# A two-layer decoder on eight cores: who spreads B, who multiplies by C, and in which order the five engines work

## The chip, the cores and the metric

One Trainium2 chip runs the same program on 8 cores. Each core has a matrix engine (TensorE, PE in the profile; PEld is its loading of weights), VectorE (DVE), ScalarE (ACT), GpSimd (POOL) and SyncE (SP), which here issues every DMA. The metric is the device time of the slowest core in microseconds, the median of several executions.

## The reference, cut to what matters

Each of 4 sequences has 256 tokens of 256 channels. Two cores share a sequence: each computes the output rows of one half, and both carry the 128 tokens of history that the state space scan needs. Layer 0 is a selective state space block, an attention-like softmax over Gram scores, and a mixture of experts. Layer 1 is a gated linear recurrence (HGRN), a thresholded adjacency row added to the rows, and a second mixture. A normalization stands behind each. The part that the change touches is the state space block:

```
hidden = silu(conv(x W_in) + bias)                   # 512 channels e
dt, B, C = split(hidden W_x)                         # 128, 16 and 16 wide
dts = softplus(dt W_dt + b_dt)                       # log(1 + exp(z))
dA  = exp(dts * A)          A = -exp(A_log)          # 16 states n
dBu = dts * B * hidden
state = dA * state + dBu    (a scan over the tokens)
y[e] = sum over n of state[e, n] * C[n]
out = (y + hidden * D) * silu(gate) W_out
```

## The kernel before, in words

**Units.** A core works on two units of 128 tokens: HIST (the half before, zeros on the first core of a pair) and OWN. Channels lie on partitions: a state of one unit is a tile of 128 partitions by 512 (4 channel blocks `t` by 128 tokens `l`).

**Startup.** SyncE loads in parts (`load_parts`, L469); engines wait for a whole part. `hid` is the input projection on TensorE, ScalarE and VectorE do the convolution (L837, L1060), a Silu makes `hs` (L847). Step `pre 1` of a unit is the product for dt and for B and C (`bc`); `pre 2` is `z` (bias product L684, main product L687) and `cT`, a transpose that makes C a column for each token; softplus of z is |z|, Exp(-|z|), Ln(1 + .) on ScalarE (L858, L860, L863) and max(z, 0) plus that on VectorE (L1076). `du = dts * hs` follows (L1081).

**B and C.** `spread_b` on SyncE stores B to DRAM (L474) and reads it back in 4 parts of 4 states, each row broadcast to all partitions (L479). C of a unit multiplies after the transpose, where a token is a partition: it is a scalar for each partition.

**One state of the scan.** POOL multiplies `dbu = du * B[n]` (L548) in a ring of 4; for OWN it also adds the carried end of HIST (L553), and it copies the ends of HIST's states (L528). ScalarE makes `dA` by four Exp of 128 x 127 into a ring of two PSUM banks (L891). VectorE scans (L1131) into `st`, a ring of 4. TensorE turns it by four transposes into one of two `h_bank`s (L573, `h_full`). Then either ScalarE scales the bank by C into `hc` (L902) and TensorE adds it to `y_bank` with an identity product (L746), or VectorE accumulates it in `acc` (L1146). VEC_STATES says which states take the second way: 9 of HIST, 7 of OWN. At JOIN `y_bank` is added to `acc` (L1151). A state's slot in `st` is free for the state four later when `h_full` is there.

**Orders.** Each of four engines has its own in-order list, the strings of ORDER: a letter takes the next step of a chain (p, q the starts of HIST and OWN, s scan, e sums, g gates, a adjacency, 0 and 1 the rest for HIST and OWN). An engine does nothing for a step that is not its own. BANK says which PSUM bank each use takes; during the scan only three `work` banks are free for all else, and a claim waits until the bank's last use is read. WARM puts products of zeros (L584, L739) ahead of a claim, to keep TensorE at work; one is two passes in the profile. Until the scan ends (L1131) VectorE interleaves HIST's layer 0 (rows `out`, attention `xat0`, mixture steps G, U, T, D of 352 columns) with OWN's scan. The ten rounds of top-k (L1090, L1093, two halves each) make the adjacency threshold and fill gaps.

**Order around the start.** TensorE: hid, qk, `pre 1` of HIST, z, ten WARM products and cT, `pre 1` of OWN, z and cT of OWN, the skip product (L729), then the scan's transposes, later `sim` (L704), gate of HIST, kv, gram. ScalarE: Softplus of HIST, the copies of dt and bc of OWN, dA of states 0 and 1, |z| and Exp of OWN, dA of states 2 and 3.

Of the kernel before, what the change touches and what calls it, by code (L numbers as in the profile page):

```python
# [34 lines left out]
KEEP_STEP = N - 4  # L35
B_PARTS = 4
# [54 lines left out]
assert all(ACT_STATES[g][-1] < JOIN[g] for g in UNITS)  # L91


def chains():

    pre = [("hid", u, k) for u in UNITS for k in HID[u]] + [("conv", HIST, k) for k in HID[HIST]]
    pre += [("pre", HIST, k) for k in range(4)]
# [8 lines left out]
    def layer0(u):  # L106
# [12 lines left out]
        "ppppqaqppppqpqqssssassseesese0esseesgesaseesseseeassgs0asse00aease100e0ess0seaasee0es0eeaasa0ae00as0",  # L119
        "sseea0aes0aaqsaea0s0s00010110010110a0010a00a1111101ea11ae1111111111011a11p1100011a1111110e1111111111",  # L120
        "1111111",
    ],
    "dve": [
        "pppppspqqpepppssssesseeseaeqqsaseeqsqeseaessseeasesegesss0s0seese00s0s0s0eese00es0eses0s000sees0ees0",
        "eseg0e1aa0a010110a010a101010101aaa01a0a1101a1110a1a110111a111a011aaa1a10saaa1110010a1111111111111111",
        "1111111",
    ],
    "act": [
        "ppqpppqppsapqppqssqssesseeseeseseseaqseess0sseseesasgseasees0se00ss1ee0sa0seges00esa0eea0ses00ease0a",
        "s0e0ses0a00a00100110001ea1110010a100s11011111111a0a11111a1a1111100110011aa0a111a1111e111111a111a1a11",  # L130
        "1a11aae",
    ],
    "pool": [
        "saassesspsasaasass00sss1peaeesssseesspessaaespspsspaqsas00sp01g0seasss00e0000sss1000aa1e0pqa01e11100",
        "0a0ee01ae0eee11e0e0a1aea1p1a1qe1aee1q11a11e001e0q10e010110111a01pa0e111a11111111se1111e011e111e11111",
        "1ga010q",
    ],
}
BANK = [int(c) for c in "726105476252012111022002002230427647543721075475362030747641202502516227643761241"]
# [5 lines left out]
    ('G0_0', 1): 1,  # L145
    ('T0_2', 0): 2,
    ('cT', 0): 10,
    ('cT', 1): 4,
    ('dt', 0): 3,
    ('hid0', 0): 17,  # L150
    ('hid1', 0): 3,
    ('scan', 0, 10): 2,
    ('scan', 0, 11): 2,
    ('scan', 0, 12): 5,
    ('scan', 0, 2): 1,
    ('scan', 0, 4): 3,
    ('scan', 1, 1): 1,
    ('scan', 1, 3): 4,
    ('scan', 1, 6): 2,
    ('sim', 0): 5,  # L160
    ('ss', 1): 7,
    ('x5T', 1): 14,
    ('z', 1): 1,
# [3 lines left out]
def steps(engine):  # L167
# [6 lines left out]
    ("adj", 0): ["qk"], ("adj", 1): ["sim"], ("kv", 0): ["kv"], ("kv", 1): ["gram"], ("adj", ROUNDS + 4): ["adjT"],  # L174
# [22 lines left out]
def decoder(nc, d, b_dram, out):  # L197
    pe_order, dve_order, act_order, pool_order = (steps(engine) for engine in ("pe", "dve", "act", "pool"))
    with ExitStack() as ctx:
# [20 lines left out]
        HID0, HID1, HID2, CTX, SSM, GATE, IDENT, ROWS, FFN0 = range(9)  # L220
# [3 lines left out]
        load_w_in(0, L, HID0)  # L224
        load_w_in(L, E, HID1)

        channel = load("channel", [P, ET * (KC + N + 2) + HT], d["channel"], HID1)
# [76 lines left out]
        hc = sb("hc", [P, HC_RING, E])  # L304
        acc = sb("acc", [P, 2, E])
# [58 lines left out]
        def bank(name):  # L364
# [14 lines left out]
        names = """warmth_ready ones_ready consts_ready who_ready a_exp a_ready gam_tanh conv0 hs_ready z_abs exp_ready sp_ready du_ready  # L379
            dA_ready dbu_ready scan_done h_full hc_done hc_used acc_done carry_ready carried dA_cleared  # L380
# [53 lines left out]
        sum_at = {key: i + 1 for i, key in enumerate(sums)}  # L434
        last_sum = {g: max(sum_at[key] for key in sums if key[0] == g) for g in UNITS}

        def state_read(i):

            g, n = divmod(i, N)
            if n in ACT_STATES[g]:  # L440
                return s["hc_done"], hc_at[g, n]
            return s["acc_done"], sum_at[g, n]


        def scan_over(i):
# [19 lines left out]
        def _(sp):  # L465
# [5 lines left out]
            def spread_b(u):  # L471

                sp.wait_ge(*read("bc", u))
                sp.dma_start(b_dram[u], b_t[0:N, u * P:(u + 1) * P]).then_inc(s["b_stored"], 16)  # L474
                sp.wait_ge(s["b_stored"], 16 * (u + 1))
                for i in range(B_PARTS):
                    n = N // B_PARTS
                    src = b_dram[u, i * n:(i + 1) * n, :].partition_broadcast(P)
                    sp.dma_start(b_rows[:, u, i * n:(i + 1) * n, :], src).then_inc(b_loaded[u][i], 16)  # L479
# [6 lines left out]
            sp.wait_ge(s["h_full"], 2 * N)  # L486
# [6 lines left out]
        def _(pool):  # L493
# [16 lines left out]
            for u in UNITS:  # L510
                gp.memset(top2[u][:], -1.0)
                gp.memset(h_tok[0][u][:, F0.total:F0.k_tiles * P], 0.0)
            pool.wait_ge(loaded[IDENT], part_size[IDENT])
            for t in range(ET):
# [3 lines left out]
            for stage, u, k in pool_order:  # L518
                if stage == "scan" and k < N:
# [3 lines left out]
                    if k % (N // B_PARTS) == 0:  # L523
                        pool.wait_ge(b_loaded[u][k // (N // B_PARTS)], 16)
# [15 lines left out]
                    if u == HIST and k == KEEP_STEP:  # L540
# [774 lines left out]
```

## Time and profile before

| | us |
|---|---|
| median of 3 runs | 163.43 (162.69 to 180.65) |
| the profiled execution's own time | 164.93 |
| its span, core 7, the slowest | 163.1 |
| spans of the eight cores | 159.2 to 163.1 |
| busy: PE, DVE, ACT, POOL | 147.1, 124.3, 85.0, 56.7 |

The span runs from the first to the last instruction of a core; 1.8 us of the time lie around it. Busy PE includes the WARM products. The rows used are those of core 7 unless said otherwise. The granted clock is TensorE's, 1.00 being 2.4 GHz.

### The profile page before, as it was taken

How to read it: one execution, taken by the hardware profiler on the slowest of the kernel's cores; microseconds unless marked ns; L12 is line 12 of the kernel's file. 1: busy time of each engine (PE TensorE's matmuls, PEld its weight loads, DVE VectorE, ACT ScalarE, POOL GpSimd, SP SyncE). 2: the span in 40 equal slices, each digit the busy share in tenths (PEclk: the TensorE clock that was granted, in tenths of full speed). 3: DMA queues.
4: the chain of work that ended last, by engine and by line, in shares of the span. 5: the costliest groups of instructions: out<-in, count | busy, mean ns of one | idle time of the engine just before them, and what ended most of it. 6: DMA issues, size and time to landing. Idle time of an engine off the chain costs nothing.

```text
span 163.1 us, 2547 instructions; the slowest of 8 cores (159.2 to 163.1 us)
## 1 busy us (share of the span) xinstructions
PE 147.1 (90%) x794; PEld 109.7 (67%) x794; DVE 124.3 (76%) x298; ACT 85.0 (52%) x228; POOL 56.7 (35%) x100
## 2 busy tenths in 40 slices
PE   7979999998989987879699999899999897699980
PEld 7968989864565675556356768676688797534860
DVE  0049135999999999999999999999999795526512
ACT  3036849999999999968683231223421321021400
POOL 1002139995898899749300011100200101200001
PEclk9999999999999999999999999999999999959999
DMA  2891088399999800000000899200000000000000
GB/s 65 172 314 41 26 141 287 67 220 252 306 317 371 322 8 0 0 0 2 2 0 6 249 296 301 118 0 0 6 0 0 0 4 0 0 0 0 0 0 32
DMA packets 8414, 16.02 MB, mean 98 GB/s; under 512 B 1009, under 2 KB 4945, under 8 KB 8018
## 3 DMA queue, kind: packets, MB, share of 16 engines
q1 hardware_dynamic: 8402, 15.87, 33.2%
q8 instruction: 6, 0.10, 0.3%
q14 instruction: 6, 0.05, 0.1%
HBM read 15.72 MB, written 0.15 MB: 97 GB/s over the span
## 4 chain that ended last, share of the span: by engine, by line
PE 41%; DVE 23%; issue 18%; POOL 9%; DMA 5%; SPq 1%; ACT 1%; DVEq 0%; POOLq 0%
PE work L602 9%; DVE scan_space L1131 7%; POOL scan_space L548 6%; PE h_bank L602 6%; DMA xT<-in_xT 5%; PE dA L602 5%; PE dA L643 4%; PE h_bank L573 3%; DVE bst L951 2%; PE h_bank L584 2%; PE y_bank L746 2%; DVE acc L1146 2%; PE work L584 1%; SPq L469 1%; PE y_bank L602 1%
## 5 line engine op out<-in xcount | busy, mean ns | idle before, releaser
L548 POOL TENSOR_TENSOR scan_space<-du,scan_space 128x512 f32<-128x512 f32 x32 | 40.5, 1269 | 6.9 <-DMA scan_space<-b_dram 6.3
L1131 DVE TENSOR_TENSOR_SCAN scan_space<-dA,scan_space 128x512 f32<-128x512 f32 x32 | 38.2, 1212 | 3.9 <-ACT dA L891 3.9
L891 ACT ACTIVATE dA<-dts,a_neg 128x127 f32<-128x127 f32 x128 | 38.9, 356 | 0.8 <-DVE scan_space L1131 0.6
L504 POOL TENSOR_TENSOR roots<-variances,mhalf 128x1 f32<-128x1 f32 x11 | 6.1, 553 | 67.1 <-DVE variances L964 60.1
L573 PEld LDWEIGHTS h_bank<-ident,scan_space 128*128 128x128 f32 x128 | 14.6, 141 | 10.2 <-issue 6.0
L573 PE MATMUL h_bank<-ident,scan_space 128*128 128x128 f32 x128 | 19.0, 276 | 1.3 <-DVE scan_space L1131 0.7
L746 PE MATMUL y_bank<-hc,ident 128*128 128x512 f32 x32 | 16.2, 593 | 0.0
L902 ACT ACTIVATE hc<-h_bank,c_cols 128x512 f32<-128x512 f32 x16 | 10.8, 672 | 0.0
L1146 DVE SCALAR_TENSOR_TENSOR acc<-h_bank,c_cols,acc 128x512 f32<-128x512 f32 x14 | 10.3, 733 | 0.0
L1060 DVE SCALAR_TENSOR_TENSOR cv<-y_bank,channel,cv 128x127 f32<-128x127 f32 (+2 forms) x6 | 1.6, 339 | 10.4 <-ACT cv L837 10.4
L584 PE MATMUL work<-warmth 128*128 128x128 f32 x72 | 9.3, 276 | 0.0
L584 PEld LDWEIGHTS work<-warmth 128*128 128x128 f32 x72 | 8.7, 192 | 0.3 <-issue 0.2
L584 PE MATMUL y_bank<-warmth 128*128 128x128 f32 x38 | 7.4, 377 | 1.0 <-POOL warmth L506 1.0
L584 PEld LDWEIGHTS y_bank<-warmth 128*128 128x128 f32 x38 | 7.2, 289 | 1.0 <-POOL warmth L506 1.0
L1090 DVE MAX8 m<-wk 128x8 f32<-128x256 f32 x18 | 7.5, 419 | 0.0
L796 ACT ACTIVATE h_t<-work 128x384 f32<-128x384 f32 (+2 forms) x7 | 3.3, 473 | 7.2 <-PE work L573 7.2
L739 PEld LDWEIGHTS h_bank<-warmth 128*128 128x128 f32 x40 | 5.3, 191 | 2.5 <-issue 1.3
L739 PE MATMUL h_bank<-warmth 128*128 128x128 f32 x40 | 6.0, 280 | 0.9 <-ACT hc L902 0.9
L602 PE MATMUL work<-wu,xsT 128*128 128x352 f32 x20 | 6.7, 459 | 0.0
L796 ACT ACTIVATE xsT<-work 128x256 f32<-128x256 f32 x4 | 1.5, 384 | 9.8 <-PE work L573 9.6
L1093 DVE MATCH_REPLACE8 wk<-m,wk 128x256 f32<-128x256 f32 x16 | 6.5, 409 | 0.0
L643 PE MATMUL work<-wd,h_t 128*128 128x256 f32 x28 | 6.5, 379 | 0.0
(285 smaller groups left out, 290.5 us busy)
## 6 DMA issues: line engine op xcount, KB each, us to landing
scan_space<-b_dram SPq DMA_DIRECT2D x8, 256.0 KB, 5.7
wu<-in_wu SPq DMA_DIRECT2D x5, 352.0 KB, 10.1
wd<-in_wd SPq DMA_DIRECT2D x4, 384.0 KB, 11.4
wg<-in_wg SPq DMA_DIRECT2D x4, 352.0 KB, 10.2
scan_space<-in_wg SPq DMA_DIRECT2D x1, 1280.0 KB, 8.3
scan_space<-in_wu SPq DMA_DIRECT2D x1, 1280.0 KB, 12.2
scan_space<-in_wd SPq DMA_DIRECT2D x1, 1280.0 KB, 15.0
w_in<-in_w_in SPq DMA_DIRECT2D x2, 256.0 KB, 5.2
```

The lines of the kernel that those rows point to most:

```text
L548: gp.tensor_tensor(tile, du[:, u], b_rows[:, u, k:k + 1, :].to_broadcast([P, ET, P]), ALU.mult).then_inc(s["dbu_ready"], 1)
L573: return nc.tensor.transpose(dst, src, ident[:, :])
L584: mm(work[i][:, 0:P], warmth[:, :], warmth[:, :], start=True, stop=True)
L602: last = mm(t[:, col:col + width], lhs(c), rhs(c), start=(c == 0), stop=(c == depth - 1))
L643: last = mm(t[:, 0:H], h_t[lay][u][:, i, :], w[:, j, :], start=(i == 0), stop=(i == f.k_tiles - 1))
L739: mm(h_bank[i % H_BANKS][:, 0:P], warmth[:, :], warmth[:, :], start=True, stop=True)
L746: last = mm(y_bank[:, :], ident[:, :], hc[:, (hc_at[u, k] - 1) % HC_RING, :], start=False, stop=(k == ACT_STATES[u][-1]))
L891: last = A(dA[i % DA_RING][:, t, 1:P], dts[:, u, t, 1:P], ACT.Exp, scale=a_neg[:, t, k:k + 1])
L902: A(hc[:, (at - 1) % HC_RING, :], h_bank[(u * N + n) % H_BANKS][:, :], ACT.Copy, scale=c_cols[:, u, n:n + 1]).then_inc(s["hc_done"], 1)
L1090: kept[lt] = mark(V.max(out=m8[:, lt, :], in_=src[:, lt, :]))
L1131: V.tensor_tensor_scan(st[:, i % ST_RING].rearrange("p t l -> p (t l)"), dA[i % DA_RING].rearrange("p t l -> p (t l)"), dbu[:, i % DBU_RIN ...
L1146: V.scalar_tensor_tensor(out=acc[:, u], in0=h, scalar=cn, in1=acc[:, u], op0=ALU.mult, op1=ALU.add).then_inc(s["acc_done"], 1)
```

## The change

It does six things. (1) TensorE spreads the B rows of HIST's states 0 to 2 (`bb`: three products of a broadcast column of the identity with `b_t`), and VectorE multiplies them with `du` straight from PSUM; POOL starts at state 3, and the DMA parts of B are cut at 3, 5, 8, 12. (2) HIST's softplus goes by min(z, 20), Exp, Ln, and a max with z; the min is VectorE's. OWN keeps |z|. (3) For five OWN states (1, 4, 7, 10, 13) POOL multiplies `st` by a spread row of C in place, and TensorE adds it to `y_bank` by four products with half the identity; these states are not turned. C rows come by DMA from DRAM, and the stored rows are twice as many. (4) VEC_STATES has 8 of HIST and 4 of OWN; ScalarE has 8 and 7 (7 and 9 before). (5) `channel` is its own part and is loaded ahead of the second half of `w_in`. (6) ORDER, BANK and WARM are new. Among the new orders: TensorE does the gate product of HIST and `bb` ahead of HIST's z, then cT without WARM products, `pre 1` of OWN (3 WARM products ahead of bc), `sim`, the skip product, and then z of OWN; ScalarE does qk, Silu of OWN and the Tanh of HIST's gate ahead of the softplus, and the copy of `sim` ahead of the first dA; gram moves behind HIST's scan, the gate of OWN ahead of OWN's state 8 on VectorE; HIST's mixture step G1 takes bank work1, last used by x2T, where before it took work0, just used by U0; and in the queue of TensorE the products of state 12 now stand between G1 and U1.

```diff
+SOFTPLUS_LINEAR = 20.0
+FRONT = 3
+B_CUTS = {HIST: (FRONT, FRONT + 2, 8, 12, N), OWN: (0, 4, 8, 12, N)}
-VEC_STATES = {HIST: (1, 3, 5, 7, 9, 11, 13, 14, 15), OWN: (1, 4, 7, 10, 13, 14, 15)}
-ACT_STATES = {g: [n for n in range(N) if n not in VEC_STATES[g]] for g in UNITS}
+VEC_STATES = {HIST: (1, 3, 5, 8, 11, 13, 14, 15), OWN: (3, 11, 14, 15)}
+C_STATES = {HIST: (), OWN: (1, 4, 7, 10, 13)}
+ACT_STATES = {g: [n for n in range(N) if n not in VEC_STATES[g] + C_STATES[g]] for g in UNITS}
...
-    ('G0_0', 1): 1,
-    ('T0_2', 0): 2,
-    ('cT', 0): 10,
-    ('hid0', 0): 17,
-    ('hid1', 0): 3,
-    ('x5T', 1): 14,
+    ('T0_0', 1): 1,
+    ('bc', 1): 3,
+    ('hid0', 0): 18,
+    ('hid1', 0): 6,
+    ('scan', 0, 2): 7,
+    ('scan', 0, 6): 6,
+    ('x5T', 1): 16,
...
             def spread_b(u):
-                sp.dma_start(b_dram[u], b_t[0:N, u * P:(u + 1) * P]).then_inc(s["b_stored"], 16)
+                sp.dma_start(b_dram[u], b_t[0:2 * N, u * P:(u + 1) * P]).then_inc(s["b_stored"], 16)
...
+                if C_STATES[u]:
+                    at = C_STATES[u][0]
+                    src = b_dram[u, N + at:N + C_STATES[u][-1] + 1:C_STEP, :].partition_broadcast(P)
+                    sp.dma_start(c_rows[:, :, :], src).then_inc(s["c_loaded"], 16)
...
         @block.gpsimd
+                if stage == "sum" and k in C_STATES[u]:
+                    i = u * N + k
+                    if k == C_STATES[u][0]:
+                        pool.wait_ge(s["c_loaded"], 16)
+                    pool.wait_ge(s["scan_done"], i + 1)
+                    at = C_AT[u, k] - 1
+                    gp.tensor_tensor(st[:, i % ST_RING], st[:, i % ST_RING], c_rows[:, at:at + 1, :].to_broadcast([P, ET, P]),
+                                     ALU.mult).then_inc(s["hp_ready"], 1)
...
         @block.tensor
+                if stage == "bb" and k == 0:
+                    t = claim("bb", u)
+                    pe.wait_ge(loaded[IDENT], part_size[IDENT])
+                    pe.wait_ge(*read("bc", u))
+                    for n in range(FRONT):
+                        last = mm(t[:, n * P:(n + 1) * P], ident[0:2 * N, n:n + 1].to_broadcast([2 * N, P]),
+                                  b_t[:, u * P:(u + 1) * P], start=True, stop=True)
+                    fill(last, "bb", u)
...
+                if stage == "sum" and k in C_STATES[u]:
+                    pe.wait_ge(s["hp_ready"], C_AT[u, k])
+                    for e in range(ET):
+                        last = mm(y_bank[:, e * P:(e + 1) * P], st[:, (u * N + k) % ST_RING, e, :], half_ident[:, :], start=False,
+                                  stop=(k == last_y[u] and e == ET - 1))
+                    last.then_inc(s["hp_used"], 1)
...
         @block.vector
                 if stage == "pre" and k == 2 and u == HIST:
+                    dve.wait_ge(*full("z", u))
+                    V.tensor_scalar(za[:, u].rearrange("p t l -> p (t l)"), work_bank("z", u)[:, :], SOFTPLUS_LINEAR, None,
+                                    ALU.min).then_inc(s["z_limited"], 1)
...
+                if stage == "bb" and k > 0:
+                    dve.wait_ge(s["du_ready"], 1)
+                    dve.wait_ge(*full("bb", u))
+                    rows_b = work_bank("bb", u)[:, (k - 1) * P:k * P].unsqueeze(1).to_broadcast([P, ET, P])
+                    last = V.tensor_tensor(dbu[:, (k - 1) % DBU_RING], du[:, u], rows_b, ALU.mult)
...
                         if i >= ST_RING:
-                            dve.wait_ge(s["h_full"], i - ST_RING + 1)
+                            before = divmod(i - ST_RING, N)
+                            if before in C_AT:
+                                dve.wait_ge(s["hp_used"], C_AT[before])
+                            else:
+                                dve.wait_ge(s["h_full"], turned_at[before])
```

## Rows read from the trace of the kernel before

**Rows 1.** Busy time of each stretch: us, PE, PEld, DVE, ACT, POOL busy (instructions), PEclk

```profile
28.88:53.54 24.66, 23.32 (x134) 15.73 (x132) 24.39 (x27) 24.39 (x72) 21.80 (x37) 1.00 0.90 262
53.54:80.10 26.56, 22.35 (x114) 14.77 (x112) 25.92 (x49) 23.70 (x71) 20.98 (x32) 1.00 0.12 43
80.10:104.50 24.40, 24.05 (x114) 17.32 (x114) 23.48 (x59) 8.34 (x22) 1.64 (x3) 1.00 0.53 163
104.50:126.20 21.70, 21.36 (x92) 15.54 (x91) 20.69 (x74) 6.22 (x14) 1.47 (x3) 1.00 0.00 1
```

**Rows 2.** Waits of TensorE from 75 to 127: line, waited for, us, times, longest

```profile
PE work L602 <- DVE h_tok L1043: 1.3, 1, 1.3
```

**Rows 3.** Timeline of the start: start us, us, engine line, tile, [idle before, releaser]

```profile
18.19 1.16 PE L687 MATMUL y_bank<-dt,w_dt 128*128 128x128 f32 x8
19.18 2.40 PE L584 MATMUL h_bank<-warmth 128*128 128x128 f32 x20
22.14 0.69 DVE L1081 TENSOR_TENSOR du<-dts,hs 128x512 f32<-128x512 f32 x1
23.07 4.95 POOL L548 TENSOR_TENSOR scan_space<-du,scan_space 128x512 f32<-128x512 f32 x4 [6.28 <-DMA scan_space<-b_dram]
24.04 2.38 ACT L891 ACTIVATE dA<-dts,a_neg 128x127 f32<-128x127 f32 x8
25.30 2.39 DVE L1131 TENSOR_TENSOR_SCAN scan_space<-dA,scan_space 128x512 f32<-128x512 f32 x2 [2.47 <-ACT dA L891]
27.42 1.16 PE L729 MATMUL y_bank<-skip_diag,hs 128*128 128x128 f32 x8
28.88 2.39 DVE L1131 TENSOR_TENSOR_SCAN scan_space<-dA,scan_space 128x512 f32<-128x512 f32 x2 [1.20 <-ACT dA L891]
```

**Rows 4.** Timeline, the steps that the new orders move

```profile
30.72 1.13 PE L704 MATMUL work<-qk 64*128 64x256 f32 x4
39.24 0.58 ACT L796 ACTIVATE sim<-work 128x512 f32<-128x512 f32 x1
41.25 1.98 PE L602 MATMUL work<-w_in,xT 128*128 128x512 f32 x4
49.99 1.28 ACT L842 ACT_TABLE_LOAD   x1
52.23 0.68 DVE L1155 SCALAR_TENSOR_TENSOR sg<-sg,work 128x512 f32<-128x512 f32 x1
```

**Rows 5.** The page's groups of C's two ways: busy us, mean ns of one

```profile
L902 ACT ACTIVATE hc<-h_bank,c_cols 128x512 f32<-128x512 f32 x16 | 10.8, 672 | 0.0
L1146 DVE SCALAR_TENSOR_TENSOR acc<-h_bank,c_cols,acc 128x512 f32<-128x512 f32 x14 | 10.3, 733 | 0.0
```

**Rows 6.** Timeline: a copy of two columns beside a POOL product, and alone

```profile
78.07 0.95 DVE L992 COPY top<-t 128x2 f32<-128x2 f32 x1
109.72 0.17 DVE L992 COPY top<-t 128x2 f32<-128x2 f32 x1
```

**Rows 7.** Chain that ended last, in order of time: TensorE once it is solid

```profile
80.24 1.42 PE work L602 x4
81.67 0.86 PE y_bank L746 x2
82.52 0.44 PE h_bank L573 x4
```

**Rows 8.** Timeline: state 12 of OWN on VectorE, and U1 of HIST on TensorE

```profile
80.02 1.22 DVE L1131 TENSOR_TENSOR_SCAN scan_space<-dA,scan_space 128x512 f32<-128x512 f32 x1
82.80 1.35 PE L602 MATMUL work<-wu,xsT 128*128 128x352 f32 x4
```

**Rows 9.** Timeline of the last mixture's first product, core 7, then core 1

```profile
142.41 3.02 PE L602 MATMUL y_bank<-scan_space,xsT 128*128 128x512 f32 x4
141.32 1.96 PE L602 MATMUL y_bank<-scan_space,xsT 128*128 128x512 f32 x4
```

**Rows 10.** The page's granted TensorE clock in 40 slices of 4.08 us, tenths

```profile
PEclk9999999999999999999999999999999999959999
```

More of the change, by code:

```diff
@@ L137 @@
     ],
 }
-BANK = [int(c) for c in "726105476252012111022002002230427647543721075475362030747641202502516227643761241"]
+BANK = [int(c) for c in "2605463762305101221100112010261276302704135772317601270142165414064503632740647254"]
 WARM = {
     ('G0_0', 0): 2,
-    ('G0_0', 1): 1,
-    ('T0_2', 0): 2,
-    ('cT', 0): 10,
-    ('cT', 1): 4,
-    ('dt', 0): 3,
-    ('hid0', 0): 17,
-    ('hid1', 0): 3,
[L152 to L160, printed above, removed]
+    ('T0_0', 1): 1,
+    ('adjT', 0): 1,
+    ('bc', 1): 3,
+    ('cT', 1): 2,
+    ('gram', 0): 4,
+    ('hid0', 0): 18,
+    ('hid1', 0): 6,
+    ('hig', 1): 1,
+    ('logit1', 1): 3,
+    ('mamba', 0): 1,
+    ('scan', 0, 1): 4,
+    ('scan', 0, 12): 1,
+    ('scan', 0, 15): 2,
+    ('scan', 0, 2): 7,
+    ('scan', 0, 3): 2,
+    ('scan', 0, 4): 2,
+    ('scan', 0, 5): 1,
+    ('scan', 0, 6): 6,
+    ('scan', 0, 8): 4,
+    ('scan', 0, 9): 5,
+    ('scan', 1, 12): 1,
+    ('scan', 1, 6): 1,
@@ L218, in load_w_in @@
             loads.append((w_in[:, :, lo:hi], d["w_in"][:, :, lo:hi], part))
[L220 removed]
+        HID0, CHAN, HID1, HID2, CTX, SSM, GATE, IDENT, ROWS, FFN0 = range(10)
         HGRN, FFN1 = FFN0 + F0.chunks, FFN0 + F0.chunks + 1
@@ L224, in decoder @@
         load_w_in(0, L, HID0)
+        channel = load("channel", [P, ET * (KC + N + 2) + HT], d["channel"], CHAN)
         load_w_in(L, E, HID1)
-        channel = load("channel", [P, ET * (KC + N + 2) + HT], d["channel"], HID1)
         loads.append((xT[:, :, P:L], d["xT"][:, :, P:L], HID2))
@@ L434, in decoder @@
         sum_at = {key: i + 1 for i, key in enumerate(sums)}
+        last_y = {g: max(ACT_STATES[g] + list(C_STATES[g])) for g in UNITS}
         last_sum = {g: max(sum_at[key] for key in sums if key[0] == g) for g in UNITS}
         def state_read(i):
-            g, n = divmod(i, N)
+            g, n = turned[i]
             if n in ACT_STATES[g]:
@@ L485, in _ @@
             load_parts(range(FFN0, FFN1))
-            sp.wait_ge(s["h_full"], 2 * N)
+            sp.wait_ge(s["h_full"], len(turned))
+            if C_AT:
+                sp.wait_ge(s["hp_used"], len(C_AT))
             load_parts((FFN1,))
@@ L730, in _ @@
                            start=(e == 0), stop=False)
-                if stage == "scan" and 0 < k <= N:
+                if stage == "scan" and 0 < k <= N and k - 1 not in C_STATES[u]:
                     i = u * N + k - 1
-                    if i >= H_BANKS:
-                        pe.wait_ge(*state_read(i - H_BANKS))
-                    elif before_scan[H0 + i]:
-                        pe.wait_ge(work_read[H0 + i], before_scan[H0 + i])
+                    at = turned_at[u, k - 1] - 1
+                    if at >= H_BANKS:
+                        pe.wait_ge(*state_read(at - H_BANKS))
+                    elif before_scan[H0 + at]:
+                        pe.wait_ge(work_read[H0 + at], before_scan[H0 + at])
                     for _ in range(WARM.get((stage, u, k), 0)):
-                        mm(h_bank[i % H_BANKS][:, 0:P], warmth[:, :], warmth[:, :], start=True, stop=True)
+                        mm(h_bank[at % H_BANKS][:, 0:P], warmth[:, :], warmth[:, :], start=True, stop=True)
                     pe.wait_ge(s["scan_done"], i + 1)
                     for e in range(ET):
-                        last = transpose(h_bank[i % H_BANKS][:, e * P:(e + 1) * P], st[:, i % ST_RING, e, :])
+                        last = transpose(h_bank[at % H_BANKS][:, e * P:(e + 1) * P], st[:, i % ST_RING, e, :])
                     last.then_inc(s["h_full"], 1)
+                if stage == "sum" and k in C_STATES[u]:
[4 more added lines that the diff above has]
+                    last.then_inc(s["hp_used"], 1)
                 if stage == "sum" and k in ACT_STATES[u]:
@@ L1123, in _ @@
                         dve.wait_ge(s["dA_ready"], i + 1)
-                        dve.wait_ge(s["dbu_ready"], i + 1)
+                        if i == FRONT - 1:
+                            dve.wait_ge(*read("bb", HIST))
+                        elif i < FRONT:
+                            dve.wait_ge(s["front_ready"], i + 1)
+                        else:
+                            dve.wait_ge(s["dbu_ready"], i + 1 - FRONT)
                         if u == OWN:
```

108 lines of the change are left out of this document (64 added, 44 removed).

## The prediction

> **What bounds the kernel now.** I read the table of busy time by stage first. From 28.88 to 53.54 (HIST's scan) VectorE is busy 24.39 of 24.66 us and ScalarE as much; from there to 80.10 (OWN's scan up to state 11) VectorE 25.92 of 26.56, TensorE only 22.35 with its WARM products in it; from 80.10 to 126.20 TensorE 45.41 of 46.10 [rows 1]. Idle time ahead of VectorE's scans stands at the start alone, 2.47 and 1.20 us for ScalarE's dA [rows 3]. The view of waits has TensorE waiting 1.3 us for VectorE's weighting of U0, where its solid stretch begins [rows 2, 7]. So there are four parts: a start set by a chain of latencies, VectorE's list up to about 80, TensorE's list to 126, and a serial tail. A microsecond off VectorE's list counts only if TensorE can then begin, or do without waiting, work that it has to do anyway.
>
> What released the first scan is the point for step (1) of the change. `du` was there at 22.83 (22.14 + 0.69) and POOL began at 23.07, so the round trip of B cost at most 0.24 us; POOL's first product (a quarter of 4.95, 1.24) ended near 24.3, and the scan began at 25.30 because dA, started at 24.04, came last [rows 3]. ScalarE had put OWN's copies of dt and bc ahead of it. The spread by TensorE removes a wait that was not last. What is last next is again dA, so the orders decide.
>
> **The start, by orders.** HIST's z ended at 19.35 (18.19 + 1.16). Ahead of it there now stand the gate product, 1.98 us [rows 4], and three spread products, six passes at 2.40/20 = 0.12, so 0.7; TensorE had no room for them there, so z ends 2.6 us later, allowing for their overlap. The min on VectorE stands for the |z| on ScalarE: no trace shows it; VectorE's pass of the same size from PSUM is 0.73 [rows 5], ScalarE's copy 0.58 [rows 4], so between 0 and +0.2 with the changed handover, and a gain is excluded as ScalarE has the same Exp and Ln behind it. Before dA of state 0 ScalarE waits for OWN's bc and for `sim`: relative to before, z +2.6, the 20 passes ahead of cT gone -2.4 [rows 3], six ahead of bc +0.7, `sim` +1.1 on TensorE and +0.6 on ScalarE [rows 4]: dA starts 2.6 us later, the first scan at 27.9. `du` at about 25.6, two products from PSUM on VectorE (bounds: 0.69 as `du`, 0.73 as an accumulation), 27.0: covered by that wait. The third scan waited 1.20 us at 28.88 for ScalarE, which did |z| and Exp of OWN in between [rows 3]; z of OWN now has `sim` and the skip product (1.16) ahead of it: 2.6 - 2.4 + 0.7 + 1.1 + 1.2 = **+3.2 us** for the third scan. The third spread product fills a hole ahead of it. Bounds: 0, if the waits overlap where I add them, to +3.6. I take the sum, because each term is a row on one in-order queue. The earlier `channel` gives nothing on core 7, where the second half of xT comes last; the gate's Tanh and the load of the table ahead of the softplus fit into ScalarE's wait for z.
>
> **HIST's scan.** VectorE loses one accumulation, 0.73 [rows 5], and the gate's product, 0.68, which moved into the start's idle time [rows 4]: **-1.4**. ScalarE is as full, and would hold it: it loses the table load 1.28, the gate's Tanh and the copy of `sim` (0.58 each), and that of gram, and gains one scaling, 0.67. So it makes room. If it did not, the 1.4 would stay a wait for dA. In TensorE's list there are 14 and 12 passes of zeros ahead of the transposes of states 1 and 5, 1.7 and 1.4 us; they lie beside scans of 1.21 and cost nothing while `h_full` isn't what VectorE's sum waits for.
>
> **OWN's scan up to U0.** Of VectorE's accumulations of states 1, 4 and 7 one (state 3) is left: -1.47; the gate of OWN is now inside: +0.68. POOL gets its five C products of 1.24 [rows 3] and is busy some 25 us in a stretch of 26 (20.98 before, rows 1), four of the five falling there. It runs up to four states ahead, so its queue should hold, with the chances below. But a tiny VectorE copy took 0.95 us beside a POOL product and 0.17 alone [rows 6]. Bounds for more such holds: 0 to 1.6 (two of them); I take +0.5, near the lower end, since there are only a handful of such tiny instructions. Sum **-0.3**. The Trainium skill (GPSIMD Engine Reference, 1. Specifications) says that POOL's SBUF interfaces are shared with VectorE, with contention from VectorE instructions in a two-port mode or with two SBUF inputs; by that rule the five products in place are not free for VectorE, though scans and accumulations, which read one side from PSUM, would not be held. By that rule, the trace agrees for the copy of [rows 6].
>
> So VectorE reaches U0 3.2 - 1.4 - 0.3 = **+1.5 us** later than before.
>
> **TensorE's solid part.** Before, G1 waited for the bank of U0 until 80.24. It now has its own, so G1 and a scaling's addition go into the idle time before; what holds TensorE is the transpose of state 12, put ahead of U1. State 12's scan ended at 81.24 [rows 8]; 81.24 + 1.5 + 0.44 (four transposes, rows 7) = 83.2 against U1's 82.80: the lag shrinks from 1.5 to **+0.4**, a gain of 1.1. Behind U1 the lists are alike but for one: before, three sets of transposes, an addition and T0; now an addition, two sets and the four products of C of state 13, which are eight passes as in the skip product (1.16 alone, 0.88 in the flow): +0.4. WARM loses two products, -0.4. **+0.4** stays at 126.2. VectorE's list of OWN is shorter by 1.4 from U0 to `out 2`, and nothing comes of it there: TensorE's own list is the bound (45.41 of 46.10).
>
> **The tail.** Core 7's first product of the last mixture took 3.02 us where core 1's took 1.96 [rows 9], and the granted clock falls to about half, from 2.4 towards 1.2 GHz, in the slice of 142.7 to 146.8 [rows 10]; that is 1.06 us, and with a part of it for the product behind I estimate 1.7. Ahead of it, TensorE ran WARM products and then stood still for a while. There are two more WARM products ahead of x5T, 0.5 us of cover. Between -1.7 and +0.2 (nothing gained, and the two of them in the way): I take the middle, **-0.9**.
>
> **Sum.** +3.2 - 1.4 - 0.3 - 1.1 + 0.4 - 0.4 - 0.9 = -0.5. The profiled execution took 164.93, so 164.4 for one like it; the median was 163.43, 1.5 below, so **162.9**. The 5 C products add no time on VectorE; if POOL's cover were gone each would cost 1.24 there.
>
> **Rivals.**
> *(A) The start costs nothing, the rest stays.* The hole between states 1 and 2 is already there, and du, dA and z may overlap in ways that I add up. If the third scan came at its old time, VectorE would reach U0 1.7 us earlier, TensorE U1 2.8 us earlier: 162.9 - 3.2 = 159.7. For it: VectorE has less work everywhere behind. Against it: gate and spread stand on TensorE in one queue with z [rows 3, 4]. Chance 0.22.
> *(B) A new wait at four scans of OWN, slower than before.* The scans of states 5, 8, 11 and 14 reuse slots whose freeing is now scan, POOL 1.24, and TensorE's four products 0.88, instead of four transposes, 0.44, and TensorE may have a mixture product of 1.42 in front [rows 5, 7]. That is 3.6 us after the scan; three scans and one sum give 4.4. It decides as soon as POOL comes to the C product more than 0.8 us late, as when its queue stands at a root (`xat0`) ahead. Then 1 to 1.3 us at each of four: +4 to +5, 167. For it: POOL's 25 of 26 us. Against it: VectorE has rows of HIST between the scans. Chance 0.15.
> *(C) The change doesn't do what it says at the start:* if the table of Silu lacks Tanh, the gate's Tanh brings a further load of 1.28 [rows 4] in front of the softplus, and z's lateness covers most of it: +0 to +1.3, 163.5. Chance 0.08.
> The forecast has 0.55.
>
> **Numbers.** This kernel's measurement tells some 2% (3.3 us: below 160.2, above 166.7) from no change. The forecast's own spread (start 0 to +3.6, holds 0 to 1.6, tail 0 to -1.7) is 161 to 165.5. The range 159.7 to 166.2 takes in (A) and (C) and leaves out (B) and a little of the far ends. Faster: (A)'s better half and more, 0.2 with what the tail adds; slower: (B) and a little, 0.15; within 2%: 0.65.
>
> **What would show it.** First scan near 27.9 and third near 32.1 on a core whose xT comes as late as core 7's; z of HIST ending near 22. `du` ahead of dA: the DMA of B no wait of any engine. HIST's scan stretch near 23.3 us. G1 of HIST issued before U0's weighting ends; TensorE's next wait one for the scan of state 12. POOL over 90% busy in OWN's scan, without VectorE waiting for it. The last mixture's first product below 3.02 us. Wrong if the third scan starts before 30 (then A), or if VectorE's scans show waits for TensorE's C products at states 5, 8, 11, 14 (then B).

## The result, and the profile after

The changed kernel took **166.69 us** (median of 4, 165.81 to 167.33), the kernel before beside it 163.9. The ratio is 1.0206, 95% interval 1.0162 to 1.025: slower, by 1.6 to 2.5%. One of before's four executions, 180.65 us, fell in a slower state of the chip; the ratio leaves it out and goes by the other three, whose median is 163.43. The forecast was 162.9 with a range up to 166.2, so both the size and the sign were wrong.

The view of the cores stands first, because the cores do not end alike:

```profile
core: us from the first to the last instruction, mean granted TensorE clock
core 0: 165.3 us, clock 0.985
core 1: 163.7 us, clock 0.997
core 2: 165.3 us, clock 0.985
core 7: 163.8 us, clock 0.998
```

The cores start their work at different moments, since their input arrives at different times. So I count from the end of HIST's Silu on each core (14.8 on core 7 before, 14.5 on core 0 after) to a few instructions that both kernels have. The next table, worked out from the timelines, has before's core 7 and 1 and after's 7 and 0. Core 7 of after had no fall of TensorE's clock; core 7 of before had its fall in the tail [rows 9, 10], and so had cores 0, 4 and 5 of before, while cores 1, 2, 3 and 6 ended at 144.4 to 144.5. The "second row" is the last `row` that the attention step (`xat0`) of a unit writes. A core is called undisturbed up to a milestone when it had no fall of the clock before it.

| us after HIST's Silu | before, 7 | before, 1 | after, 7 | after, 0 |
|---|---|---|---|---|
| first scan | 10.5 | 10.4 | 12.8 | 12.8 |
| third scan | 14.0 | 14.0 | 16.7 | 16.7 |
| HIST's `out 2` ends | 40.5 | 40.4 | 43.2 | 43.2 |
| second row of HIST | 56.2 | 56.2 | 59.5 | 59.5 |
| OWN's `out 2` ends | 75.5 | 75.5 | 78.3 | 79.3 |
| second row of OWN | 89.1 | 89.0 | 92.5 | 93.6 |
| last norm before the last mixture | 126.1 | 126.0 | 129.2 | 130.3 |
| end | 146.1 | 144.4 | 147.5 | 148.6 |

**The start is late by 2.7 us at the third scan, and that never comes back.** On an undisturbed core the end is 3.1 us late, so all the rest nets to 0.4. The rows on core 0 are these (timeline of TensorE, then of VectorE; start, us, engine, line, what; L720 is `bb`, the spread of B):

```profile
16.67 1.98 PE L638 MATMUL y_bank<-w_in,xT 128*128 128x512 f32 x4
18.59 0.93 PE L720 MATMUL h_bank<-b_t,ident 32*128 32x128 f32 x6
20.34 1.16 PE L732 MATMUL work<-dt,w_dt 128*128 128x128 f32 x8
...
21.53 0.69 DVE L1124 TENSOR_SCALAR za<-work 128x512 f32<-128x512 f32 x1 [1.52 <-PE work L732]
24.40 0.69 DVE L1143 TENSOR_TENSOR du<-dts,hs 128x512 f32<-128x512 f32 x1
25.12 1.28 DVE L1149 TENSOR_TENSOR scan_space<-du,h_bank 128x512 f32<-128x512 f32 x2
27.27 1.23 DVE L1212 TENSOR_TENSOR_SCAN scan_space<-dA,scan_space 128x512 f32<-128x512 f32 x1 [0.86 <-ACT dA L947]
31.20 1.23 DVE L1212 TENSOR_TENSOR_SCAN scan_space<-dA,scan_space 128x512 f32<-128x512 f32 x1 [0.99 <-ACT dA L947]
```

The gate and the spread stand in front of z, and both scans still wait for ScalarE's dA, as in [rows 3]. The products of B are ready (26.4) before dA is: what the spread by TensorE takes away was not last, and isn't now.

**The stretches.** Busy time of core 7 in stretches that answer to [rows 1] (columns: PE, PEld, DVE, ACT, POOL busy with their instructions, granted clock, DMA). The first two end at the same instructions as in [rows 1], but the second starts at the end of HIST's `out 2`, where that of before starts 1.8 us ahead of it, at the last scan. The ends of the last two, 106.7 and 129.0, match those of before only to about half a us:

```profile
30.87:55.53 24.66, 23.16 (x145) 17.02 (x144) 23.34 (x26) 23.38 (x72) 21.84 (x35) 1.00 0.95 238
57.30:83.40 26.10, 23.46 (x124) 16.39 (x122) 24.74 (x46) 23.01 (x67) 22.97 (x33) 1.00 0.17 58
83.40:106.70 23.30, 21.76 (x104) 15.96 (x104) 22.47 (x59) 8.31 (x21) 3.87 (x6) 1.00 0.55 170
106.70:129.00 22.30, 22.11 (x97) 16.23 (x98) 20.88 (x74) 6.14 (x14) 1.65 (x4) 1.00 0.00 1
```

HIST's scan is as long as before, 24.66, with VectorE busy 1.05 us less in it. Its waits there are the following (us in total, times, longest). The 1.0 us for dA is the one ahead of the third scan, where the stretch begins, so 0.2 of that line lies inside it, as in before; the two waits for `h_bank` are new:

```profile
DVE scan_space L1212 <- ACT dA L947: 1.2, 2, 1.0
DVE acc L1224 <- PE h_bank L609: 0.6, 1, 0.6
DVE acc L1227 <- PE h_bank L609: 0.4, 1, 0.4
```

U0's weighting and U1 on core 7, in the order of time (VectorE, then TensorE):

```profile
82.84 0.58 DVE L1099 SCALAR_TENSOR_TENSOR h_tok<-h_tok,quad,work 128x352 f32<-128x352 f32 x1
84.70 0.63 PE L609 MATMUL h_bank<-ident,scan_space 128*128 128x128 f32 x4 [2.00 <-DVE scan_space L1212]
85.16 1.35 PE L638 MATMUL work<-wu,xsT 128*128 128x352 f32 x4
```

U0 ends at 83.42, 69.3 us after the Silu, where before had 65.3 (80.10 less 14.84): 4.0 late. U1 starts 71.0 after it, where before had 68.0 (82.80): 3.0 late. From U0's end to OWN's second row VectorE is busy 22.47 of 23.30 and TensorE 21.76: TensorE is not solid there. TensorE's longest wait in that stretch is the one above, for the scan of state 12:

```profile
PE h_bank L609 <- DVE scan_space L1212: 2.2, 2, 2.0
```

**The fall of the clock has moved.** Core 0 (stretches of 82 to 90, columns as above) stood still for 2.0 us within 82 to 86, waiting for the scan of OWN's state 12, and then ran at 0.50, 1.2 GHz instead of 2.4:

```profile
82.00:84.00 2.00, 1.04 (x10) 0.80 (x8) 1.96 (x3) 0.26 (x1) 1.86 (x3) 1.00 0.00 0
84.00:86.00 2.00, 0.97 (x5) 1.00 (x6) 2.00 (x3) 1.08 (x4) 0.87 (x2) 0.81 0.02 4
86.00:88.00 2.00, 2.00 (x4) 1.09 (x4) 2.00 (x3) 1.90 (x6) 1.27 (x1) 0.50 0.00 0
```

Cores 0 and 2 have it and are 1.1 us later from there on. Core 7 stood still as long and kept 1.00. This fall is not in every execution: in two of the changed kernel's four, which took 165.81 and 166.17 us, the longest core spans were 163.9 and 164.4 and no core's mean granted clock was below 0.993. These two are above before's 163.43 as well, so the fall adds to the loss and is not the whole of it.

The fall in the tail, which four of before's eight cores had, is on none of the changed kernel's eight, nor on any core in the profiled runs of the four experiments. The last mixture's first product on core 7 is the second row here, 1.96 where [rows 9] has 3.02. TensorE stood 0.7 and 0.6 us shortly ahead of that product in before, and 0.2 us once here (both on core 7; core 1 of before had the waits of 0.7 and 0.6 too, and no fall):

```profile
139.74 3.40 PE L620 MATMUL h_bank<-warmth 128*128 128x128 f32 x29
144.83 1.96 PE L638 MATMUL work<-scan_space,xsT 128*128 128x512 f32 x4
```

The slowest core, by sum: input 0.4 earlier (Silu at 14.5 for 14.8), third scan +2.7, all of the middle +0.4, mid fall +1.1, tail fall -1.7: **+2.1** (161.0 to 163.1 on the cores' own clocks, +2.2 in the spans of 163.1 and 165.3). The medians are further apart, 3.3 (166.69 and 163.43), because before's profiled execution was 1.5 above its median and the changed kernel's 0.5 above its own; what made these executions differ, the profiles do not show.

### The profile page after: what moved, and what is told of

It is laid out like the page before. It is cut to its first block, busy times and chain, and to the rows that moved or that the text cites. A ratio compares the mean times of both kernels' runs of the same rounds, so it can differ in the third digit from the quotient of the medians.

```text
span 165.3 us, 2637 instructions; the slowest of 8 cores (163.1 to 165.3 us)
## 1 busy us (share of the span) xinstructions
PE 151.4 (92%) x842; PEld 116.4 (70%) x842; DVE 125.7 (76%) x298; ACT 84.0 (51%) x226; POOL 60.1 (36%) x103
## 4 chain that ended last, share of the span: by engine, by line
PE 47%; DVE 25%; issue 16%; ACT 9%; POOL 1%; POOLq 0%; DVEq 0%; ACTq 0%
PE work L638 9%; PE work L620 5%; DVE scan_space L1212 5%; ACT dA L947 5%; PE h_bank L679 4%; PE h_bank L609 4%; PE dA L638 4%; PE y_bank L799 3%; PE h_bank L785 3%; PE h_bank L638 2%; DVE bst L1007 2%; DVE h_tok L1099 2%; PE y_bank L638 2%; PE work L609 2%; DVE wk L1165 2%
## 5 line engine op out<-in xcount | busy, mean ns | idle before, releaser
L575 POOL TENSOR_TENSOR scan_space<-du,scan_space 128x512 f32<-128x512 f32 x29 | 36.9, 1273 | 9.7 <-DVE du L1143 9.6
L609 PEld LDWEIGHTS h_bank<-ident,scan_space 128*128 128x128 f32 x108 | 12.8, 142 | 7.2 <-issue 5.5
L679 PE MATMUL h_bank<-wd,h_t 128*128 128x256 f32 x56 | 12.9, 379 | 0.0
L785 PEld LDWEIGHTS h_bank<-warmth 128*128 128x128 f32 x72 | 9.2, 191 | 3.3 <-issue 1.4
L785 PE MATMUL h_bank<-warmth 128*128 128x128 f32 x72 | 10.5, 282 | 0.9 <-ACT hc L958 0.8
L679 PEld LDWEIGHTS h_bank<-wd,h_t 128*128 128x128 f32 x56 | 10.2, 190 | 1.2
L1116 DVE SCALAR_TENSOR_TENSOR cv<-work,channel,cv 128x128 f32<-128x128 f32 (+3 forms) x12 | 3.3, 340 | 9.9 <-ACT cv L890 9.9
L638 PE MATMUL work<-wu,xsT 128*128 128x352 f32 x28 | 10.6, 507 | 0.0
L638 PEld LDWEIGHTS work<-wu,xsT 128*128 128x128 f32 x28 | 5.6, 211 | 2.7 <-issue 0.8
L638 PE MATMUL work<-wg,xsT 128*128 128x352 f32 (+1 forms) x20 | 6.9, 466 | 0.1
L588 POOL TENSOR_TENSOR scan_space<-scan_space,c_rows 128x512 f32<-128x512 f32 x5 | 6.4, 1273 | 1.1 <-DVE scan_space L1212 1.1
## 6 DMA issues: line engine op xcount, KB each, us to landing
scan_space<-in_wu SPq DMA_DIRECT2D x1, 1280.0 KB, 12.2
```

Of the source, the lines that this page charges most:

```text
L609: return nc.tensor.transpose(dst, src, ident[:, :])
L638: last = mm(t[:, col:col + width], lhs(c), rhs(c), start=(c == 0), stop=(c == depth - 1))
L679: last = mm(t[:, 0:H], h_t[lay][u][:, i, :], w[:, j, :], start=(i == 0), stop=(i == f.k_tiles - 1))
L785: mm(h_bank[at % H_BANKS][:, 0:P], warmth[:, :], warmth[:, :], start=True, stop=True)
```

## The experiments

Four kernels ran on one chip beside before (163.22 in that group), three timed rounds each. What is said of cores is read from the one profiled execution of each kernel. Two falls are marked: the *middle* one just shown, and a *late* one between 96 and 118 us, at a granted clock of 0.81 to 0.87, which the profiled run of after did not have and all four of these had on some cores.

### Orders of the start put back (e1_start)

The gate product of HIST goes back behind the transposes of state 9 and `sim` behind those of state 1, ScalarE's and VectorE's steps with them; the banks of these uses change too. The list of TensorE and the WARM entry are shown, the rest is left out:

```diff
-        "ppppppqqappgpqpqasqssssssseesesseeeaseesseseseseesaasesa01s0ee0ssea0s0ase0gseaa0s00eeaaepsaee000aass",
+        "ppppppqqapppqpqsqsssasssseesesseeeasgeesseseseseesaasesa01s0ee0ssea0s0ase0gseaa0s00eeaaepsaee000aass",
...
-    ('bc', 1): 3,
+    ('cT', 0): 6,
```

> The changed kernel with the start's orders as they were before (HIST's gate product behind the transposes of state 9, sim behind those of state 1, ScalarE's and VectorE's gate steps and ScalarE's copy of sim back behind the scans, no WARM ahead of bc, six passes ahead of cT); the spread of B by TensorE and the min stay. Theory (the start's orders are what is late, and it is carried to the end): the first scan comes 10.4 to 10.8 us after HIST's Silu instead of 12.8, the third 14.0 to 14.4 instead of 16.7, and every later milestone and the time go down by 1.5 to 2.3 us (the gate's 0.68 on VectorE is paid again in HIST's scan): 164.4 to 165.2. Rival 1 (the three spread products and their two products on VectorE are what is late): first scan still over 11.5, gain under 1. Rival 2 (VectorE's start is not on the path): milestones at the end of HIST's scan move, the time does not.

Measured: **170.93 us** (169.14 to 171.38), ratio 1.0481 (1.0424 to 1.0537). On cores 0 and 1 the first scan came 10.7 us after the Silu and the third 14.9, so the orders are worth 2.1 and 1.8 us at the start, as the theory had it to within 0.5. What stays of the lateness against before, 0.2 and 0.9 us, goes to all that this run kept: the spread by TensorE, the min and the parts of the load. But HIST's `out 2` ended at 44.5 (43.2 in the changed kernel): the stretch from the third scan grew from 26.5 to 29.6 us, and nothing was gained, 1.3 us was lost. Waits of VectorE there, core 1 (the 1.3 is the one ahead of the third scan):

```profile
DVE scan_space L1212 <- ACT dA L947: 2.4, 5, 1.3
DVE acc L1227 <- PE h_bank L609: 1.8, 1, 1.8
```

Behind the third scan one wait for TensorE has grown by 1.4 us and those for ScalarE by 0.9 (from 0.2 to 1.1), and the gate's 0.7 of work is back: 3.0 of the 3.1. TensorE itself waits for ScalarE ahead of ten passes of zeros, 1.51 us where the changed kernel has 0.42 (timeline of TensorE):

```profile
42.25 1.38 PE L785 MATMUL h_bank<-warmth 128*128 128x128 f32 x10 [1.51 <-ACT hc L958]
43.47 0.60 PE L609 MATMUL h_bank<-ident,scan_space 128*128 128x128 f32 x4
```

So work that is taken out of the start goes into a stretch whose order was laid out without it, and costs more there. On cores 2, 3, 4, 5 and 7 the start had a further fall of the clock. The first fence is core 1's row of TensorE's timeline, the second core 3's; the product of dt took 2.08 us where the other's took 1.16, the granted clock of 18 to 22 was 0.64 against 1.00, and the first scan came at 12.2 to 12.3:

```profile
19.14 1.16 PE L732 MATMUL work<-dt,w_dt 128*128 128x128 f32 x8
```
```profile
17.54 2.08 PE L732 MATMUL work<-dt,w_dt 128*128 128x128 f32 x8
```

What was ahead of it: without the gate product, TensorE stood 0.71 us for the Silu and 0.45 us for `b_t` just before. In the changed kernel the gate product fills the second hole and no core had this fall. Cores 0, 1 and 6 had the same two waits and no fall, so whether it is the filling or chance is not settled; the five cores lost 1.6 us each by it. Theory and rivals: the theory is right at the start and wrong on the end. Rival 1 (spread and its products are what is late) falls: the first scan came at 10.7 on undisturbed cores, not over 11.5. Rival 2 (the end of HIST's scan moves, the time does not) did not come either: the end of HIST's scan moved the other way, later by 1.3.

### Fewer passes of zeros in HIST's scan (e2_warm)

```diff
-    ('scan', 0, 1): 4,
+    ('scan', 0, 1): 2,
-    ('scan', 0, 2): 7,
-    ('scan', 0, 3): 2,
+    ('scan', 0, 2): 2,
+    ('scan', 0, 3): 1,
-    ('scan', 0, 5): 1,
-    ('scan', 0, 6): 6,
-    ('scan', 0, 8): 4,
-    ('scan', 0, 9): 5,
+    ('scan', 0, 6): 2,
+    ('scan', 0, 8): 1,
+    ('scan', 0, 9): 2,
```

> The changed kernel with fewer passes of zeros ahead of the transposes in HIST's scan (7, 2, 6, 4 and 5 passes become 2, 1, 2, 1 and 2, and so on; each pass is two products' worth or less). Theory (passes of zeros put in front of TensorE's transposes turned the 1.4 us of work that VectorE lost in HIST's scan into waits for h_bank): the waits of 0.57 and 0.37 us in HIST's scan vanish, the stretch from the third scan to out 2 of HIST shrinks from 24.7 to about 23.9, time 0.6 to 1.0 lower. Rival (ScalarE holds the stretch, or the wait for dA moves behind): stretch and time unchanged within 0.2. Third possibility: the granted clock falls in HIST's scan for lack of work on TensorE, and the time rises.

Measured: 168.19 us (167.77 to 168.66), ratio 1.0311 (1.0255 to 1.0366). HIST's `out 2` ended at 42.6 on all cores instead of 43.2, and OWN's at 77.7 instead of 78.3 on the undisturbed cores 1, 2 and 4: **-0.6 us, carried on**. The waits left on VectorE (core 1) in HIST's scan are 1.2 for dA, 1.0 of it ahead of the third scan as before the edit, and 0.4 for one accumulation; the one of 0.6 ahead of the first accumulation, that of state 1, is gone:

```profile
DVE scan_space L1211 <- ACT dA L946: 1.2, 2, 1.0
DVE acc L1226 <- PE h_bank L608: 0.4, 1, 0.4
```

The edit shortens seven places at once; the wait that went is the one behind the passes in front of state 1's transposes (14 at L785), so these did cost what the prediction called covered. The time got worse all the same, because of the clock: five cores had the middle fall (+1.1) where the changed kernel had it on two, and all eight had the late fall, worth 2.0 us on cores 0 to 3 and 1.0 on the others. Core 0, for instance:

```profile
84.00:86.00 2.00, 2.00 (x7) 1.50 (x6) 2.00 (x4) 2.00 (x7) 1.27 (x1) 0.50 0.00 0
110.00:114.00 4.00, 4.00 (x12) 2.45 (x11) 2.62 (x13) 0.97 (x4) 0.00 (x0) 0.81 0.00 0
```

Theory confirmed for the first wait, at 0.6 us; the third possibility (the clock pays it back) came true at another place than it named. In HIST's scan itself the clock stayed whole.

### C products of one column (e3_tiny)

The five GpSimd products with C do one column of a tile's 128 in each block; nearly all of the multiplication of states 1, 4, 7, 10 and 13 by C is left out. The edit:

```diff
-                    gp.tensor_tensor(st[:, i % ST_RING], st[:, i % ST_RING], c_rows[:, at:at + 1, :].to_broadcast([P, ET, P]),
+                    gp.tensor_tensor(st[:, i % ST_RING, :, 0:1], st[:, i % ST_RING, :, 0:1], c_rows[:, at:at + 1, 0:1].to_broadcast([P, ET, 1]),
```

> The changed kernel whose five GpSimd products of OWN's states with C do one column instead of 512 (nearly all of that multiplication is left out). Theory (the products in place hold VectorE's tiny instructions at the shared port): VectorE's holds of 1.26, 0.98 and 0.87 us in OWN's scan fall to 0.1 to 0.3, U0 comes 1.0 to 1.5 earlier against the end of HIST's row, and the time falls by about 1. Rival (other GpSimd products, those with B, do the holding): U0 earlier by under 0.3, the time the same. With either, scans and accumulations keep their mean.

Measured: **165.24 us** (165.05 to 165.35), ratio 1.012 (1.0071 to 1.0169), 0.9% under the changed kernel's ratio; the two intervals just overlap, so the milestones carry the reading. HIST's `out 2` ended at 43.2, as in the changed kernel; HIST's second row at 58.8 instead of 59.5; U0's end at 67.5 instead of 69.3 (core 1); OWN's `out 2` at 76.5 on all cores instead of the 78.3 of the undisturbed ones: **-1.8 us**, already whole at U0, and carried on (145.8 instead of 147.5 at the end on the undisturbed cores). The groups of VectorE in OWN's scan, by line (instructions, busy us, mean ns), core 1, the changed kernel in 57.2 to 92.3:

```profile
L1212 DVE TENSOR_TENSOR_SCAN scan_space<-dA,scan_space 128x512 f32<-128x512 f32 x15 | 17.7, 1210 | 0.5 <-ACT dA L947 0.5
L1227 DVE SCALAR_TENSOR_TENSOR acc<-h_bank,c_cols,acc 128x512 f32<-128x512 f32 x3 | 2.2, 732 | 0.1
L1050 DVE TENSOR_TENSOR wf<-sc,rest 128x8 f32<-128x8 f32 x1 | 1.3, 1257 | 0.0
L1048 DVE COPY top<-t 128x2 f32<-128x2 f32 x1 | 1.0, 986 | 0.0
L1268 DVE TENSOR_TENSOR er<-es,roots 128x1 f32<-128x1 f32 x1 | 0.9, 866 | 0.0
L1045 DVE TENSOR_SCALAR sc<-exr,rri,quad 128x8 f32<-128x8 f32 x1 | 0.5, 547 | 0.0
```

and this experiment's, in 57.0 to 90.3:

```profile
L1212 DVE TENSOR_TENSOR_SCAN scan_space<-dA,scan_space 128x512 f32<-128x512 f32 x15 | 17.7, 1211 | 0.6 <-ACT dA L947 0.5
L1227 DVE SCALAR_TENSOR_TENSOR acc<-h_bank,c_cols,acc 128x512 f32<-128x512 f32 x3 | 2.2, 735 | 0.1
L1050 DVE TENSOR_TENSOR wf<-sc,rest 128x8 f32<-128x8 f32 x1 | 0.9, 853 | 0.0
L1048 DVE COPY top<-t 128x2 f32<-128x2 f32 x1 | 0.2, 169 | 0.0
L1268 DVE TENSOR_TENSOR er<-es,roots 128x1 f32<-128x1 f32 x1 | 0.2, 153 | 0.0
L1045 DVE TENSOR_SCALAR sc<-exr,rri,quad 128x8 f32<-128x8 f32 x1 | 0.7, 718 | 0.0
```

Four tiny instructions took 1257 + 986 + 866 + 547 = 3656 ns, and 853 + 169 + 153 + 718 = 1893 ns without the products: 1.76 us, which is the whole of the 1.8. Scans and accumulations are the same to 3 ns. These four are of 19 instructions of at most 8 columns in the stretch; the other 15 took 92 to 249 ns each and differ by at most 25 between the two runs. 853 and 718 are left, so the products with B hold too. They did so in before already, where other instructions met them (core 1, 54.2 to 89.3):

```profile
L992 DVE COPY top<-t 128x2 f32<-128x2 f32 x1 | 0.9, 944 | 0.0
L1188 DVE TENSOR_TENSOR es<-es 128x1 f32<-128x1 f32 x1 | 0.9, 879 | 0.0
L984 DVE TENSOR_TENSOR rnmx<-rmx,roots 128x1 f32<-128x1 f32 x1 | 0.5, 516 | 0.0
L989 DVE TENSOR_SCALAR sc<-exr,rri,quad 128x8 f32<-128x8 f32 x1 | 0.3, 293 | 0.0
L994 DVE TENSOR_TENSOR wf<-sc,rest 128x8 f32<-128x8 f32 x1 | 0.2, 166 | 0.0
```

`es` takes 153 in the changed kernel, `rnmx` 232 and `er` 133 here. All tiny instructions of this stretch but the three BATCH_NORM_AGGREGATE, which are alike, took 4.46 us in before, 5.61 in the changed kernel and 3.83 without its C products. So the C products cost the changed kernel 1.8 against itself without them; against before, which had holds of its own beside its B products, **the holds cost 1.15**. Which tiny instruction meets a product depends on the moment. The theory is shown for the holds; its sizes were too small: a gain of about 1 was expected, and `wf` and `sc` should have fallen to 0.3 or less.

The Trainium skill (SBUF — State Buffer, SBUF: two separate sides) states that VectorE and GpSimd contend for one port pair as an exclusive lock, taken for a whole instruction, with VectorE's two-port modes and its instructions of two SBUF inputs on one side. By that rule, the trace agrees: 986 against 169 ns for a copy of two columns is a wait of most of one product (1274 ns on POOL), and the large instructions, the same to 3 ns, show no slowing by a shared bandwidth.

### U1 ahead of the transposes of state 12 (e4_t12)

```diff
-        "ap0p0es0eesaass0ee0ses000101a000a110101010a0e0101a011111111111111111a1101e1a1aa01a001111p01111q11111",
+        "ap0p0es0eesaa0ssee0ses000101a000a110101010a0e0101a011111111111111111a1101e1a1aa01a001111p01111q11111",
```

> The changed kernel with the product U1 of HIST's feed-forward put ahead of the transposes of OWN's state 12 instead of behind them. Theory (TensorE's 2.0 us of standing for that scan is what drops its granted clock to 0.50 on two of the cores): the wait of 2.0 goes, no slice near 86 to 88 is below 0.8 on any core, and the cores that were 1.1 us later than the others at out 2 of OWN are level with them; on the other cores nothing or at most -0.5 (VectorE is the bound there). Rival (the prediction's claim that TensorE's own list sets the pace from 80 to 126): every core gains 1.1 to 1.3. Other rival: the transposes of state 12 come too late and VectorE or ScalarE waits for them, +0.5 to +1.

Measured: 167.39 us (166.47 to 168.35), ratio 1.0246 (1.0173 to 1.0318), no different from the changed kernel. U1 started 69.4 us after the Silu on core 0 where the changed kernel's core 7 has 71.0. The wait of 2.0 us for the scan of state 12 is gone, and 0.2 is left for a later one; others, of 1.1 and 0.9, came at other places in 78 to 92 (core 0):

```profile
PE y_bank L799 <- ACT hc L958: 1.1, 1, 1.1
PE work L638 <- DVE h_tok L1099: 0.9, 1, 0.9
```

OWN's `out 2` ended at 78.3 and its second row at 92.5 on the undisturbed cores 0 to 3, and the end on 0 and 1 came at 147.6: **the milestones of the changed kernel to 0.1**. U1 came 1.6 us earlier and nothing followed, so TensorE's list does not set the pace there; the rival that held the prediction's claim wanted 1.1 to 1.3 on every core, and falls. No core had the middle fall. Whether the wait of 2.0 us is what brings it stays open. In the profiled runs it hit 2 of 8 cores in the changed kernel, 5 of 8 with fewer passes and 0 of 8 with the start's orders put back, all three with that wait of 2.0 on every core; and 0 of 8 twice where the longest wait was 0.9 (the one-column products) or 1.1 (this one). Two of the changed kernel's four executions show no such fall either, so 0 of 8 here can be chance. That six cores went through the wait at full clock shows that it is not enough. The late fall cost cores 2 and 3 another 1.9 us, and cores 4 to 7 about 0.8, on a TensorE that was busy all the time (core 3):

```profile
110.00:114.00 4.00, 4.00 (x13) 2.46 (x12) 2.46 (x12) 0.89 (x3) 0.00 (x0) 0.81 0.00 0
```

## Why the prediction was wrong, by its own steps

The forecast's sum was -0.5; the slowest cores' was +2.1. Term by term, forecast and then measured: start +3.2, +2.7; HIST's scan -1.4, 0; OWN's scan up to U0 -0.3, +1.3; U1 -1.1, -1.0; behind U1 0, +0.1; tail -0.9, -1.7; and two that it did not have, the new fall of the clock, +1.1, and an earlier input, -0.4. The two steps that turned the sign are HIST's scan and OWN's scan up to U0; without the new fall the sum is still +1.0.

**The start, +3.2: right in kind, 0.5 too large.** The first scan came 2.3 late (2.6 forecast), the third 2.7 late (3.2). The step order, the last wait (dA) and `du` ahead of dA were as written. Rival A (the start costs nothing) is out. The 0.5 is overlap between terms, which the prediction held possible and did not take; which of them overlapped was not traced.

**HIST's scan, -1.4: failed, measured 0.** VectorE's work did shrink, by 1.05 in the stretch of 24.66, and came back as 1.0 of waits for `h_bank`; the waits for dA inside the stretch are 0.2 as before. The failed sentence is that the passes of zeros "lie beside scans of 1.21 and cost nothing": the experiment with fewer of them got 0.6 back. A cover was named without checking when the accumulation behind it asks for its bank. What holds the other 0.4, and whether ScalarE's dA would then be last, stays open.

**OWN's scan up to U0, -0.3: failed, measured +1.3** (U0 is 4.0 late instead of 2.7 at HIST's `out 2`). The accumulations left and the gate came in as said. The mis-sized term is the holds: +0.5 taken, bounds 0 to 1.6; against before it measured 1.15, all of it ahead of U0, so the bounds held and the value in them did not. The prediction took the low end because there are only a handful of tiny instructions; four of 19 were enough, at up to 1.1 each, with POOL busy 22.97 of 26.10 (88%, where over 90 was expected). It had the price of one in [rows 6] (0.95 against 0.17) and used less than one. The second part was put at nothing: 0.5 us of new wait for dA and 0.2 for a product of TensorE. The last 0.25 of the 1.6 is not assigned to anything.

**TensorE solid from 80: failed.** The -1.1 at U1 came true (U0 is 4.0 late, U1 3.0), but it is worth nothing, since VectorE, busy 22.47 of 23.30 from U0 to OWN's second row, is the bound. The claim rested on 45.41 of 46.10 for before [rows 1]. In the same rows VectorE stood at 23.48 of 24.40 in the first half, and there I should have asked whether it is the one waited for. What VectorE saved behind U0 (one accumulation and the gate, 1.4) did give 1.2 back by OWN's `out 2`, where the prediction said that nothing comes of it. Handing TensorE its U1 1.6 us earlier moved no milestone, and the 1.8 that VectorE was spared ahead of U0 went through to the end: that is what shows which of the two is the bound.

**The tail, -0.9: right in direction.** -1.7, the far end of its bounds, on the cores that had the fall: four of before's eight, the slowest among them, against none of the 40 cores in the five later profiles. On the other four cores the tail is as long as it was (18.4 and 18.3). That two more passes of zeros ahead of x5T did it was argued, not tried.

**Not foreseen: a new fall of the clock**, +1.1 on cores 0 and 2, behind a wait of 2.0 us that the new order of TensorE contains, in the profiled execution and not in all. The prediction wanted "TensorE's next wait one for the scan of state 12", and that is what stood there; it priced the wait and not what the clock might do behind it; that the wait causes the fall is not shown.

**Rival B** (waits of VectorE for TensorE's C products at states 5, 8, 11 and 14) did not occur: VectorE had no such wait, and POOL, busy 60.1 us of the span on the slowest core, kept up. Its figure, 167, is near the measured time by luck. **Rival C** (a further table load ahead of the softplus) did not occur: there is one load ahead of it.

Open: whether the orders of the start with fewer passes of zeros, or before with only the passes ahead of x5T, would beat both kernels. Neither was tried; every variant that ran is slower than before. The spread by TensorE was not tried without the min and the new parts of the load, nor the C products against the accumulations that they replace.

## What to carry to other kernels

Work taken off an engine is a gain only if what the engine waits for next is ready early. For each stretch, name that next wait and price all that stands ahead of it in the queue of the engine that makes it, passes of zeros included. GpSimd's long products were not free beside VectorE's tiny instructions: price a meeting at up to one product, and count the meetings that the kernel before has already. Put a share of each engine's busy time against the others' in the same rows before calling one the bound, and test it by handing it its work earlier.

## What was unexpected of the hardware

- A VectorE instruction on 8 columns took 1257 ns and a copy of two columns 986 beside GpSimd products of 1274 ns; the copy took 169 without the C products. In the kernel before, with B products alone, other tiny ones were long: 944, 879 and 516. Scans and accumulations of 512 columns were not slowed.
- One wait of 2.0 us of TensorE was followed by a granted clock of 0.50 on two of eight cores and by 1.00 on the other six, in the same program; in another build with that wait it was none of eight.
- In four experiments the granted clock was 0.81 to 0.87 for several microseconds between 96 and 118 us with TensorE busy 4.00 of 4.00 us. The Trainium skill (TensorE: Matmul & The Clock Gate, Seeing it yourself) tells of a limiter that puts all four cores of a die at 13/16 of the clock under dense matmuls. By that rule the trace agrees on the 0.81, and for cores 0 to 3 of the experiment with fewer passes, all at 0.82 from 104 to 118; it differs for the experiment with U1 ahead, where cores 2 and 3 had 0.82 and cores 0 and 1 kept 1.00. The changed kernel's profiled run had none of it, and why stays open.
